# The front of a causal attention layer: head sums moved ahead of the values, squares and casts moved to other engines, a constant built in the stage before

**Profiler page.** The page is one execution under the profiler, slowest core; times in us unless marked ns, Lnnn a source line. Parts: engine busy times, 40 slices in busy tenths (PEclk is TensorE's granted clock), DMA queues, the critical chain, the costliest instruction groups (busy, mean ns, idle before and its releaser), DMA issues. The chain is left out here.

```text
span 2624.7 us, 57527 instructions
## 1 busy us (share of the span) xinstructions
PE 2175.4 (83%) x22021; PEld 1133.0 (43%) x22050; DVE 1885.9 (72%) x2884; ACT 1507.6 (57%) x3176; POOL 744.1 (28%) x1323
## 2 busy tenths in 40 slices
PE   5888567799999999966766999998679887876678
PEld 2663344133333333225742444444447546655533
DVE  5556766999999999725347878875586496657577
ACT  2563553388888888852431777777359357542321
POOL 3780000000000000003730222222386385504356
PEclk8997777699999999987975999999889998987789
DMA  2220002411211212000113232321110010000000
GB/s 90 76 68 2 12 1 70 103 48 35 54 36 46 54 28 55 3 20 23 51 42 109 55 80 57 80 58 28 43 34 17 10 37 6 20 25 3 1 0 17
DMA packets 79726, 104.66 MB, mean 40 GB/s; under 512 B 35288, under 2 KB 53882, under 8 KB 79455
## 3 DMA queue, kind: packets, MB, share of 16 engines
q1 hardware_dynamic: 67102, 90.22, 12.8%
q10 hardware_dynamic: 9856, 5.64, 1.0%
q0 software_dynamic: 2496, 5.12, 0.7%
HBM read 80.53 MB, written 14.09 MB: 36 GB/s over the span
## 5 line engine op out<-in xcount | busy, mean ns | idle before, releaser
L974 DVE TENSOR_REDUCE l1a_core_mpart<-l1a_core_psA 128x1 f32<-128x1024 f32 x512 | 600.6, 1218 | 39.4 <-PE l1a_core_psA L886 27.7
L956 ACT ACTIVATE l1a_core_prob<-l1a_core_psB 128x512 f32<-128x512 f32 x1024 | 551.9, 596 | 101.2 <-PE l1a_core_psB L901 83.7
L1318 ACT ACTIVATE l2a_core_prob<-l2a_core_psB 128x384 f32<-128x384 f32 (+3 forms) x656 | 303.5, 526 | 133.5 <-PE l2a_core_psB L1256 129.8
L1343 DVE TENSOR_REDUCE l2a_core_mpart<-l2a_core_psA 128x1 f32<-128x1024 f32 (+4 forms) x352 | 290.9, 878 | 40.6 <-PE l2a_core_psA L1238 38.8
L913 PE MATMUL l1a_core_psV<-l1a_core_prob,l1a_core_vh 128*32 128x512 f32 x2048 | 266.5, 596 | 0.2 <-ACT l1a_core_prob L956 0.2
L901 PE MATMUL l1a_core_psB<-l1a_core_qh,l1a_core_kh 75*32 75x512 bf16 x2560 | 196.3, 383 | 0.5 <-ACT l1a_core_prob L956 0.5
L1272 PE MATMUL l2a_core_psV<-l2a_core_prob,l2a_core_vh 128*32 128x256 f32 (+3 forms) x1856 | 168.0, 419 | 0.4
L1183 POOL TENSOR_SCALAR_AFFINE_SELECT l2a_core_prob<-l2a_core_prob 128x128 f32<-128x128 f32 x256 | 74.3, 294 | 313.8 <-ACT l2a_core_prob L1318 310.5
L846 POOL CAST l1a_core_mb<-l1a_core_negm 128x16 bf16<-128x16 f32 x16 | 3.2, 198 | 472.2 <-PE l1a_core_psA L886 408.3
L1256 PE MATMUL l2a_core_psB<-l2a_core_qh,l2a_core_kh 75*32 75x512 bf16 (+3 forms) x1720 | 134.8, 338 | 0.9 <-ACT l2a_core_prob L1318 0.7
L901 PE MATMUL l1a_core_psB<-l1a_first_qh,l1a_first_kh 75*32 75x512 bf16 x1536 | 119.2, 387 | 4.8 <-ACT l1a_core_prob L956 4.8
(11 more groups left out here) (739 smaller groups left out, 4572.1 us busy)
## 6 DMA issues: line engine op xcount, KB each, us to landing
l2f_tab<-in_rotary SPq DMA_DIRECT2D x32, 128.0 KB, 2.1
l0a_core_qh<-qparts SPq DMA_DIRECT2D x36, 96.0 KB
l0a_core_kh<-kparts SPq DMA_DIRECT2D x36, 96.0 KB
l1a_core_qa<-qparts SPq DMA_DIRECT2D x32, 96.0 KB
l1a_core_ka<-kparts SPq DMA_DIRECT2D x32, 96.0 KB
l2a_core_qa<-qparts SPq DMA_DIRECT2D x32, 96.0 KB
l2a_core_ka<-kparts SPq DMA_DIRECT2D x32, 96.0 KB
l1a_core_qh<-qparts SPq DMA_DIRECT2D x30, 96.0 KB
```

The lines of the kernel that those rows point to most:

```text
L956: nc.scalar.activation(prob[u % (2 * PER_KB)][:], psB[u % 3][:], ACT.Exp, scale=scale).then_inc(b_exped, 1)
L974: nc.vector.tensor_reduce(mpart[:, n // 2, n % 2:n % 2 + 1], psA[i % 2][:], AX.X, ALU.max).then_inc(a_freed, 1)
L1318: nc.scalar.activation(prob[n % RING][:, 0:cols], psB[n % 3][:, 0:cols], ACT.Exp, scale=scale).then_inc(b_exped, 1)
L1343: ins = nc.vector.tensor_reduce(mpart[:, place, part:part + 1], psA[i % 2][:, lo * P:hi * P], AX.X, ALU.max)
```

**Timings so far.**

| | before |
|---|---|
| median of 3 runs | 2623.45 us (2623.34 to 2624.08) |
| profiled execution, its own time | 2626.48 us |
| its span in the trace | 2624.7 us |
| mean granted TensorE clock | 0.896 |
| busy: TensorE / VectorE / ScalarE / GpSimd | 2175.4 / 1885.9 / 1507.6 / 744.1 us |

**Task.**

```python
q = silu(x @ Wq.T); k = silu(x @ Wk.T); v = silu(x @ Wv.T)      # each split into 16 heads
r_q = norm(q, axis=-1); r_k = norm(k, axis=-1)                  # per token and head
q_dir = q / (r_q + 1e-6); k_dir = k / (r_k + 1e-6)
scores = einsum(q_dir, k_dir) * (r_q * sq) * (r_k * sk)
probs = softmax(where(tril, scores, -inf))
return (probs @ v) @ Wo.T
```

**Change tried.** The sum matrix is built by GpSimd at the end of `l1_experts`, in the tile `CT`, which is free there. In the front, both head sums follow the projections of queries and keys at once; the factors of the queries are spread before the values are projected, those of the keys behind. The values use the two `psF` banks where they used four `psQ` banks. VectorE takes the squares, ScalarE the two casts of each half of the parts; the subtractions stay on VectorE. The parts have a semaphore for each half, the queries' parts are finished and picked before the keys', and the stores to HBM follow that order. Where there is no bias, VectorE clears the bias tile before it sets the ones of `kh`; this holds for the second layer too. The order in the first two layers is otherwise as before.

```diff
+class HeadSums(Stage):
+    def build(self, pool):
+        nc, v = self.nc, self.m.rearrange("p s (h t) -> p s h t", h=H)
+        nc.gpsimd.memset(self.m, 1.0).then_inc(self.step, 1)
+        for n, (base, cm, pattern) in enumerate((
...
+            pool.wait_ge(self.step, n + 1)
+            nc.gpsimd.affine_select(out=v, in_=v, compare_op=ALU.is_ge, fill=0.0, base=base,
+                                    pattern=pattern, channel_multiplier=cm).then_inc(self.step, 1)
...
-            if head_scales:
-                pe.wait_ge(gathered, 5)
-                norms(0)
-            for t in range(NT):
...
-            if head_scales:
-                norms(1)
-                for n in range(2 * NC):
...
+            if head_scales:
+                norms(0)
+                norms(1)
+                spread_out(0)
+                values(psF)
+                spread_out(1)
+                pe.wait_ge(v_ready, NC)
+            else:
+                values(psQ)
             first.pick_rows(pe, psF, part_step)
...
-                    nc.scalar.activation(rest[which][:, c * CH:(c + 1) * CH], qk[which][:, c * CH:(c + 1) * CH],
-                                         ACT.Square).then_inc(squared, 1)
...
+            def cast_first(which, half):
+                sem, f, r, p1, p2, p3 = part_of(which, half)
+                act.wait_ge(scaled, NC * which + 2 * (half + 1))
+                nc.scalar.activation(p1, f, ACT.Copy).then_inc(sem, 1)
+
+            def cast_second(which, half):
+                sem, f, r, p1, p2, p3 = part_of(which, half)
+                act.wait_ge(sem, 2)
+                nc.scalar.activation(p2, r, ACT.Copy).then_inc(sem, 1)
...
+            for which in range(2):
+                act.wait_ge(norm2_ready, which + 1)
+                nc.scalar.activation(nrm[:, which, :], psN[which][:, 0:SEG], ACT.Sqrt).then_inc(norm_ready, 1)
+            cast_first(0, 0)
+            cast_first(0, 1)
+            value(0, psF)
+            cast_second(0, 0)
+            value(1, psF)
+            cast_second(0, 1)
+            value(2, psF)
+            value(3, psF)
+            cast_first(1, 0)
+            cast_first(1, 1)
+            first.fill(act, psF, range(0, 2))
+            cast_second(1, 0)
+            first.fill(act, psF, range(2, 4))
+            cast_second(1, 1)
+            first.fill(act, psF, range(4, 8))
...
-            first.set_ones()
             if not has_bias:
                 nc.vector.memset(bqk[:], 0.0).then_inc(zeroed, 1)
+                first.set_ones()
...
+            for n in range(2 * NC):
+                c, which = chunk(n)
+                f = qk[which][:, c * CH:(c + 1) * CH]
+                dve.wait_ge(qk_ready, n + 1)
+                nc.vector.tensor_tensor(rest[which][:, c * CH:(c + 1) * CH], f, f, ALU.mult).then_inc(squared, 1)
+            factors(0)
+            scale(0, 0)
+            factors(1)
+            scale(0, 1)
+            leave_first(0, 0)
+            leave_first(0, 1)
+            leave_second(0, 0)
+            scale(1, 0)
+            leave_second(0, 1)
+            scale(1, 1)
+            leave_first(1, 0)
+            leave_first(1, 1)
+            leave_second(1, 0)
+            leave_second(1, 1)
```

More of the change, by code:

```diff
@@ L106, with __init__ @@
 class FirstHead(Stage):
-    def __init__(self, nc, name, halves=False):
+    def __init__(self, nc, name, halves=False, queries_first=False):
         super().__init__(nc, name)
-        self.nc, self.halves = nc, halves
+        self.nc, self.halves, self.queries_first = nc, halves, queries_first
         self.qh, self.kh = [self.sb(n, [P, S], BF16) for n in ("qh", "kh")]
@@ L154, in make_picks, with picked_chunk @@
                     copy(k[:, :, i], one)
+    def picked_chunk(self, n):
+        return (n // NC, n % NC) if self.queries_first else (n // 2 % 2, n // 4 * 2 + n % 2)
     def pick_rows(self, pe, psF, part_step):
@@ L158, in pick_rows @@
         for n in range(2 * NC):
-            which, c = n // 2 % 2, n // 4 * 2 + n % 2
-            pe.wait_ge(part_step[which], 4 * (n // 4 + 1))
+            which, c = self.picked_chunk(n)
+            pe.wait_ge(part_step[which][c // 2], 4)
             if n >= 2:
@@ L166, in pick_rows, with fill @@
             ins.then_inc(self.picked, 1)
-    def fill(self, act, psF):
+    def fill(self, act, psF, chunks=range(2 * NC)):
         act.wait_ge(self.ones_set, 1)
-        for n in range(2 * NC):
-            which, c = n // 2 % 2, n // 4 * 2 + n % 2
+        for n in chunks:
+            which, c = self.picked_chunk(n)
             act.wait_ge(self.picked, n + 1)
@@ L1352, in causal_attention_core, with head_sums, __init__ @@
     st.close(first)
+def head_sums(g):
+    return g.CT[:, 0:P // H * P].rearrange("p (s m) -> p s m", s=P // H)
+class HeadSums(Stage):
+    def __init__(self, nc, g):
+        super().__init__(nc, "l2a_sums")
+        self.nc, self.m, self.step = nc, head_sums(g), self.sem("step")
+    def build(self, pool):
+        nc, v = self.nc, self.m.rearrange("p s (h t) -> p s h t", h=H)
+        nc.gpsimd.memset(self.m, 1.0).then_inc(self.step, 1)
+        for n, (base, cm, pattern) in enumerate((
+                (0, 1, [[0, P // H], [-HD, H], [0, P // H]]), (HD - 1, -1, [[0, P // H], [HD, H], [0, P // H]]),
+                (0, 0, [[-1, P // H], [0, H], [1, P // H]]), (0, 0, [[1, P // H], [0, H], [-1, P // H]]))):
+            pool.wait_ge(self.step, n + 1)
+            nc.gpsimd.affine_select(out=v, in_=v, compare_op=ALU.is_ge, fill=0.0, base=base,
+                                    pattern=pattern, channel_multiplier=cm).then_inc(self.step, 1)
 def attention_front(nc, g, name, first, weights, func=None, spread_queries=False):
@@ L1367, in attention_front @@
         st.sem("projected"), st.sem("qk_ready"), st.sem("v_projected"), st.sem("v_ready"))
-    part_step = [st.sem("q_part_step"), st.sem("k_part_step")]
+    part_step = [[st.sem(f"{n}_part_step{half}") for half in range(2)] for n in ("q", "k")]
     zeroed, v_biased = st.sem("zeroed"), st.sem("v_biased")
@@ L1374, in attention_front, with part_of, split @@
         nrm, dn = st.sb("nrm", [P, 2, SEG]), st.sb("dn", [P, 2, SEG])
-        gather = st.sb("gather", [P, P // H, P])
+        gather = head_sums(g)
         psN = [st.ps(f"psN{i}") for i in range(2)]
-        gathered = st.sem("gather_built")
     def chunk(n):
         return (n % NC, n // NC) if head_scales else (n // 2, n % 2)
-    def split(dve, both=range(2)):
+    def part_of(which, half):
+        cols = slice(half * S // 2, (half + 1) * S // 2)
+        return (part_step[which][half], qk[which][:, cols], rest[which][:, cols], *(x[:, cols] for x in parts[which]))
+    def split(dve):
         for half in range(2):
-            if head_scales:
[L1387 to L1390, removed]
+            dve.wait_ge(qk_ready, NC * (half + 1))
             for step in range(4):
-                for which in both:
-                    sem, f, r = part_step[which], qk[which][:, cols], rest[which][:, cols]
-                    p1, p2, p3 = (x[:, cols] for x in parts[which])
+                for which in range(2):
+                    sem, f, r, p1, p2, p3 = part_of(which, half)
                     if step:
-                        dve.wait_ge(sem, 4 * half + step)
+                        dve.wait_ge(sem, step)
                     if step == 0:
@@ L1409, in _ @@
         def _(sp):
-            for half in range(2):
+            order = [(which, half, i) for which in range(2) for half in range(2) for i in range(3)] if head_scales else [
+                (which, half, i) for half in range(2) for i in range(3) for which in range(2)]
+            for which, half, i in order:
                 cols = slice(half * S // 2, (half + 1) * S // 2)
[L1412 to L1415, removed]
+                sp.wait_ge(part_step[which][half], (1, 3, 4)[i])
+                sp.dma_start((g.qparts, g.kparts)[which][:, i, cols], parts[which][i][:, cols]).then_inc(stored, 16)
         @block.tensor
@@ L1437, in _, with values, spread_out @@
                 nc.tensor.matmul(out, w[:, which, :], x, start=True, stop=True).then_inc(projected, 1)
-            if head_scales:
-                pe.wait_ge(gathered, 5)
-                norms(0)
-            for t in range(NT):
[L1442 to L1448, removed]
-                norms(1)
-                for n in range(2 * NC):
-                    c, which = chunk(n)
-                    if n >= 4:
+            def values(banks):
+                for t in range(NT):
+                    c = t // 4
+                    if t % 4 == 0 and not head_scales:
+                        pe.wait_ge(qk_ready, c + 5)
+                    elif t % 4 == 0 and c >= 2:
+                        pe.wait_ge(v_ready, c - 1)
+                    nc.tensor.matmul(banks[c % len(banks)][:, t % 4 * P:(t % 4 + 1) * P], g.XnT[:, t * P:(t + 1) * P], w[:, 2, :],
```

(67 more changed lines are left out.)

**Estimate beforehand.** A TensorE and ScalarE chain was taken to bound the front up to the first factor, VectorE from there. Factors 10 us earlier, then 31 us instead of 30.0, made a 9 us gain: 2614.5 us, from 2609 to 2621.

**Effect.** Run time stayed within half a per cent, down by 0.26%.

| | before | changed |
|---|---|---|
| median of 20 runs | 2621.32 us (2611.14 to 2626.30) | 2614.85 us (2603.30 to 2622.25) |
| ratio | | 0.9974, 95% interval 0.9965 to 0.9983 |
| profiled execution: own time, span | 2626.48, 2624.7 us | 2607.94, 2606.2 us |

The ratio is 6.8 us less (4.5 to 9.2). The two profiled executions differ by 18.5 us, which is not the change: the 20 runs of either kernel spread over 15 to 19 us. Of the 18.5 us, 7 arise where the change acts; most of the rest arises between 1880 and 2160 us in stages that the change doesn't touch. So the stretches around the change are read by themselves, from mark to mark. First three marks of the kernel before that the earlier trace rows doesn't hold, with its columns: the last weighed tile of the expert stage, the first two additions of expert rows, and the first projection of the front.

A forecast was written before the change was run, and what follows sets the result against it.

The forecast's parts named there:

- both head sums behind the projections: Front of the causal layer: sums start 2.83 us earlier without the matrix wait, so the factors start 10 us earlier.
- no gain behind the first factor: Front, first factor to last copy: the new order laid out by durations gives 31 us, where it was 30.0.
- 5.5 us of casts that leave VectorE: Behind the first factor: eight casts of 0.69 us leave VectorE; on ScalarE one should take about 1 us.
- cast and subtraction alternate between two engines: Behind the first factor: named, without its own size, among the reasons to expect no gain there.
- the values with a table load: Behind the first factor: values and one more table load fall there, a reason for no gain; no separate size.
- GpSimd's 8.22 us in the expert tail: End of the expert stage: building the matrix there should be hidden behind the read back of expert rows.
- the low clock in new gaps: Front: sums, factor spread and picks at about twice their time add some 13 us, about 2627 us; slower 0.05.

**Why the prediction was right, and where it was not.**

**The main cause.** The sum matrix left the front (the stretch from the first projection to the last copy). Before, TensorE waited 2.83 us for the matrix and then took the first head sums in 5.21 us, at a granted clock of 0.70; with the matrix built in the stage ahead there is no wait, and the sums take 3.62 us at 1.00. Moved alone into the kernel before, the matrix shortened the front from 53.77 to 48.57 us: 5.20 of the 8.81 us that the whole change brings there. The expert tail, which is the end of the stage ahead from the last weighed tile to the first projection, pays 1.68 us for it. So 7.13 us are left by the trace, of which the matrix alone brings 3.53; taken back in the changed kernel, it costs front and tail 5.06. The timed ratio of 0.9974 is 6.8 us.

The other 3.6 us come from the casts on ScalarE or from the order of the head sums, and either of the two is enough: with the order put back alone the front took 45.58 us, with the casts put back alone 43.61, with both put back 49.33, and 44.96 as changed.

**The time itself was met in part by luck.** 2614.5 us was forecast as 9 us less than 2623.45, the median of three runs. Over 20 runs the kernel before took 2621.32 us, so 2614.85 us is a gain of 6.8. By the trace, the forecast of 10 us at the first head factor, 1 lost behind it and nothing in the expert tail became 10.97, 2.16 and 1.68.

**Right: both head sums behind the projections bring the first head factor forward by 10 us.** It came 10.97 us earlier, 12.81 us into the front instead of 23.78. Of that the matrix alone brings 5.20 (18.58); the order brings the other 5.8, as the kernels with the casts put back show, with and without the order (13.03 and 18.83).

**Near in size, with a reason that holds in part: no gain behind the first factor.** The prediction let the 5.5 us of casts that leave VectorE be used up by two things: cast and subtraction alternate between two engines, and the values with a table load fall into this stretch. It laid out 31 us; it took 32.15, and 29.99 before. The alternation is not what costs: with the order put back alone the casts alternate in the same way, and the stretch took 26.79 us. What costs is the values behind the casts. In the changed kernel ScalarE works off two casts and has to load the silu table (1.28 us) before it takes the values, so TensorE waits 3.97 us for a free bank. It then works at the low clock: the second half of the values took 3.78 us, where the first half took 1.95. The keys' spread took 4.78 us instead of 3.62, and VectorE waited 3.38 us for it. So where the casts are on ScalarE, the early first factor is paid back: with the order put back the factors start 6.0 us later, but the stretch takes 26.79 us instead of 32.15, and the 6.0 us are back but for 0.6.

Where the casts stay on VectorE, the order keeps its gain: the stretch behind the first factor took 30.58 us with the new order and 30.50 without it, and the front 43.61 and 49.33.

So the sum was near, by terms that don't add up as the prediction had them. The casts were taken to bring nothing: they gain 3.75 us where the values stand ahead of the factors (49.33 to 45.58), because VectorE then has 19 us of work behind the factors where it had 24.5, and lose 1.35 us where the values stand behind them (43.61 to 44.96), because there they keep ScalarE from the values. The new order without the casts on ScalarE has the shortest front of all.

**Wrong: GpSimd's 8.22 us in the expert tail should be hidden behind the read back of expert rows.** They were not: the selects ran from 1328.1 to 1336.6 us, the rows came at 1333.9, and the first two additions took 3.14 us instead of 1.42. The tail took 1.68 us more. With the matrix put back into the front alone, the tail was back at 24.77 us and the additions at 1.42. This is the largest single term by which the 9 us forecast became 7.

**The way in which it could have ended slower** was the low clock in new gaps, at 13 us. The gap came, one of 3.97 us, and the clock fell, but for some 6 us of TensorE's work: it cost the values 1.8 us and the keys' spread 1.2. The last picks ran at 0.50 before as well as after, so they added nothing. The windows of the changed kernel over its first spread and first values, the wait, the second half of the values and the keys' spread show it; the column behind the five engines is the granted clock:

```profile
1368.18:1373.58 5.40, 5.40 (x33) 4.80 (x31) 4.09 (x6) 1.44 (x2) 0.00 (x0) 1.00 0.12 49
1373.58:1377.55 3.97, 0.00 (x1) 0.00 (x1) 3.26 (x4) 2.99 (x4) 0.00 (x0) 0.89 0.00 0
1377.55:1381.12 3.57, 3.57 (x16) 3.57 (x17) 1.23 (x1) 2.81 (x4) 0.00 (x0) 0.50 0.34 133
1381.12:1385.83 4.71, 4.71 (x17) 3.70 (x17) 2.30 (x3) 1.49 (x2) 0.00 (x0) 0.75 0.32 122
```

The clock is 1.00 (2.4 GHz) while TensorE works without a pause, falls in the idle stretch, is 0.50 (1.2 GHz) through the values, and rises again in the middle of the spread.

**What to carry to other kernels.**

Two changes to one chain need not be worth their sum: here order and casts brought 5.72 and 3.75 us each alone, and 4.37 together. Undo each alone and both together before either is credited, and read the length of the stage, where the time of the whole spreads by more than the effect. Work moved into an idle engine's time in the stage before is hidden only if it doesn't slow the engine that this stage waits for: look at which of its instructions lie beside it. In a fixed order of an engine's work, an early start of one chain pays nothing if the next chain's input (here the values through ScalarE) stands behind it.

**What the runs showed of the hardware.**

**GpSimd's selects and VectorE's two-input instructions hold each other up.** The line of the additions that ran beside the selects in the changed kernel (shortest, median and longest, ns), and the squares in the kernel with the matrix put back:

```profile
L2647 DVE TENSOR_TENSOR X<-X,l1e_back x2: 798/1552/2307, 1333.9 to 1334.8; 128x512 f32<-128x512 f32 x2
```

```profile
L1589 DVE TENSOR_TENSOR l2a_front_restq<-l2a_front_qT x4: 693/2416/2422, 1345.8 to 1351.1; 128x512 f32<-128x512 f32 x4
```

Alone such an instruction takes 0.69 us. Beside the selects, of 2.0 us each alone, most took 2.3 to 2.4 us: the time of about one select and a little more, so each seems to wait for a whole select to end. The four selects took 9.39 us beside the squares, and 8.22 alone. The Trainium skill, page "SBUF — State Buffer", section "SBUF: two separate sides", says that a GpSimd instruction that reads SBUF and a VectorE instruction with two SBUF inputs compete for a port pair which the first to start holds for its whole length. The trace agrees, with 2416 ns where the instruction alone takes 690.

**TensorE's clock in the attention core of two runs, left open.** With the casts put back alone and with the matrix put back alone, the attention core behind the front took about 5.6 us longer than in the other five traces (459.3 us from the last copy to the first spread of the normalisation, against 453.6 to 453.7). Windows of 50 us from the last copy on show a clock of 0.97 in the fifth, the eighth and the ninth of them, in both of these traces, and 1.00 in the other windows after the first; in the other five traces every window after the first shows 1.00. With the casts put back:

```profile
1540.25:1590.25 50.00, 47.48 (x674) 23.30 (x670) 40.19 (x53) 37.67 (x83) 11.43 (x42) 1.00 0.26 70
1590.25:1640.25 50.00, 47.52 (x651) 22.98 (x640) 38.30 (x52) 35.20 (x77) 10.60 (x39) 0.97 0.29 68
```

This fits the times: the casts put back gave the shortest front but no shorter a time. By the marks, 10.16 us less in the front, 1.70 more in the tail and 5.6 more in the core make 2.9 us less than before, and the interval of its ratio is 1.0 to 7.6 us; without the core it would be 8.5. That most of the timed runs had the longer core is not shown, and whether the dips belong to these kernels or to these executions is open: one trace of each was read.
